# Slot attention of a four-layer model: three iterations written out, left keys repeated for row tiles

**Profile.** One profiled execution on the slowest core, in us unless ns is written; L12 is line 12 of the kernel. 1 busy time (PEld: TensorE's weight loads), 2 busy tenths in 40 slices (PEclk: granted clock), 3 DMA queues, 4 the chain that ended last, 5 costly groups with the idle time before them and its releaser, 6 DMA issues. The chain is left out here.

```text
span 2691.2 us, 34040 instructions
## 1 busy us (share of the span) xinstructions
PE 2070.2 (77%) x11672; PEld 1484.7 (55%) x11672; DVE 1287.6 (48%) x2467; ACT 749.8 (28%) x1807; POOL 271.1 (10%) x429
## 2 busy tenths in 40 slices
PE   4799699968979797608999999688882079996535
PEld 2588455542323233507999997577761068885412
DVE  5776322226463654501222222676665744444567
ACT  2355011112121212202233332365540023332243
POOL 0121011110000000051111111311120000000000
PEclk9799699988979898658999999899996589998767
DMA  2100100000000000256777774200000012210100
GB/s 77 59 1 1 35 0 0 0 0 4 0 0 0 0 0 5 72 217 246 300 301 299 301 300 155 79 1 1 1 1 0 0 63 75 79 71 6 33 0 32
DMA packets 48090, 189.67 MB, mean 70 GB/s; under 512 B 5747, under 2 KB 31707, under 8 KB 36844
## 3 DMA queue, kind: packets, MB, share of 16 engines
q0 software_dynamic: 14304, 131.08, 12.8%
q1 hardware_dynamic: 33684, 57.23, 6.1%
HBM read 171.72 MB, written 16.58 MB: 70 GB/s over the span
## 5 line engine op out<-in xcount | busy, mean ns | idle before, releaser
L1846 PEld LDWEIGHTS bank<-weights_b,expert_weights 128*128 128x128 f32 x2496 | 326.6, 193 | 16.0 <-issue 1.7
L1846 PE MATMUL bank<-weights_b,expert_weights 128*128 128x128 f32 x2496 | 331.4, 276 | 1.1 <-ACT weights_b L1877 1.1
L1906 DVE TENSOR_TENSOR weights_b<-weights_b,bank 128x128 f32<-128x128 f32 x312 | 89.6, 287 | 356.9 <-ACT weights_b L1888 353.7
L1888 ACT ACTIVATE weights_b<-bank 128x128 f32<-128x128 f32 x312 | 86.5, 277 | 295.3 <-PE bank L1846 291.9
L1365 PE MATMUL bank<-slot_attn,slot_values 128*128 128x512 f32 (+1 forms) x288 | 150.8, 627 | 0.0
L1123 PE MATMUL bank<-xn_feat,weights_b 128*128 x320 | 147.6, 605 | 3.9 <-DVEq L1257 3.9
L1365 PE MATMUL bank<-xn_feat,weights_a 128*128 128x512 f32 x288 | 141.7, 629 | 3.3 <-DVE slot_attn L1433 3.3
L1856 PE MATMUL bank<-xn_feat,weights_b 128*128 128x256 f32 x416 | 126.5, 386 | 7.7 <-DVE weights_b L1906 7.4
L1147 DVE TENSOR_TENSOR hidden<-silu,bank 128x512 f32<-128x512 f32 x40 | 27.5, 687 | 157.9 <-ACT silu L1141 156.9
L1365 PEld LDWEIGHTS bank<-xn_feat,weights_a 128*128 128x128 f32 x288 | 52.2, 195 | 89.6 <-issue 89.6
L1365 PEld LDWEIGHTS bank<-slot_attn,slot_values 128*128 128x128 f32 (+1 forms) x288 | 47.3, 189 | 97.8 <-issue 97.8
(11 more groups left out here) (453 smaller groups left out, 4128.9 us busy)
## 6 DMA issues: line engine op xcount, KB each, us to landing
weights_b<-in_L_gates SPq DMA_DIRECT2D x8, 2048.0 KB, 7.9
sorted_x<-weights_b SPq DMA_DIRECT2D x1, 4992.0 KB, 16.2
weights_b<-sorted_x SPq DMA_DIRECT2D x39, 128.0 KB, 8.7
sorted_y<-weights_b SPq DMA_DIRECT2D x39, 128.0 KB, 8.1
weights_a<-place_rows_wide SPq DMA_DIRECT2D x8, 512.0 KB, 3.6
x_tok<-in_x SPq DMA_DIRECT2D x1, 2048.0 KB
out_x<-x_tok SPq DMA_DIRECT2D x4, 512.0 KB, 2.9
consts<-in_consts SPq DMA_DIRECT2D x1, 1344.0 KB
```

Source lines behind the costliest of these rows:

```text
L1846: mm = pe.matmul(c.banks[m % 4][:, j * SG:(j + 1) * SG], w[:, o:o + P], xsT[:, p, k, :], start=(k == 0), stop=(k == KD - 1), skip_group_ch ...
L1888: act.activation(sg[:, m % 4, :], c.banks[m % 4][:, 0:SG], ACT.Silu).then_inc(s["silu_done"], 1)
L1906: dve.tensor_tensor(hT[:, m % 4, :], sg[:, m % 4, :], c.banks[m % 4][:, SG:2 * SG], ALU.mult).then_inc(s["h_ready"], 1)
```

**Starting point.**

| What | Value |
|---|---|
| Time, median of 3 runs | 2695.02 us (2694.74 to 2696.51) |
| The profiled execution's own time | 2692.94 us |
| Its span in the profile | 2691.2 us |
| Busy over the whole span | PE 77%, PEld 55%, DVE 48%, ACT 28%, POOL 10% |
| Preparation of keys and values before the slot iterations | about 587 to 610 us of the span |
| Slot iterations, first instruction to last slot update | 610.2 to 1050.9 us, 440.7 us |
| Last row of the first iteration's gates, of the second's | about 753 us, about 900 us |
| ScalarE table loads in the slot iterations | 9, 1283 ns each |
| One VectorE reciprocal of 128x512 in them | 3.35 us, 24 of them |
| One POOL operation of 128x256 on two inputs, just before | 612 ns |

**Task.**

```python
Pn = rmsnorm(P, input_norm_w)
k_proj, v_proj = Pn @ Wk.T, Pn @ Wv.T
for _ in range(3):
    q_proj = rmsnorm(slots, slot_norm_w) @ Wq.T
    scores = einsum('bkd,bmd->bkm', q_proj, k_proj) * SCALE
    attn = softmax(scores, axis=-2)                  # over the 1,024 slots
    attn = attn / (sum(attn, axis=-1, keepdims=True) + EPS)
    updates = einsum('bkm,bmd->bkd', attn, v_proj)
    slots = gru_cell(updates, slots, wih, whh, bih, bhh)
# gru_cell: r = sigmoid(xr + hr), z = sigmoid(xz + hz)
#           n = tanh(xn + r * hn), new = (1 - z) * n + z * h
```

**Patch.** The loop over iterations is written out as N = 12 chunk steps, taken in pairs; a pair is one batch element in one iteration. Between the gates of one pair stand mean squares, scores and column sums of the next pair, which belongs to the other batch element. The left 26 keys are kept four times, at rows 0, 32, 64 and 96, so that the left scores, weights and values stand on four groups of 32 rows; the left matmuls of the three gates stand one behind another, each from another group of rows and into another bank, and so do those of the two column sums. The two halves of the squares are added before the mean (one matmul in place of two); the squares of later iterations are formed on GpSimd, those of the first in the preparation. ScalarE's order becomes reset, update, candidate, two roots, reset, update, candidate, exponentials, and so on. Unchanged helpers (root, exponentials, sigmoids, the VectorE operations themselves) are left out below.

```diff
         mq = c.sb(ctx, "slot_keys", [P, KD, B * M])
+        ml = c.sb(ctx, "slot_keys_left", [P, KD, B, P])
         vw = c.sb(ctx, "slot_values", [P, B, 2, GRU])
         gb = c.sb(ctx, "gate_biases", [P, 6])
+        sq = c.xn[:, :].rearrange("p (c k n) -> p c k n", c=NC, k=KD)
+        slots = c.xnT
         with ExitStack() as prep:
-            layer1_prepare(c, prep, wq, wk, wv, wih, mq, vw, gb)
-        sq = c.xn[:, :].rearrange("p (c k n) -> p c k n", c=NC, k=KD)
-        rbc = c.sb(ctx, "slot_rstd", [P, NC, CH])
+            layer1_prepare(c, prep, wq, wk, wv, wih, mq, ml, vw, gb, sq)
+        rbc = c.sb(ctx, "slot_rstd", [P, 2, CH])
         ex = c.sb(ctx, "slot_scores", [P, 2, B * S])
...
+        R_, HN, Z_, XIN, SC = 0, 1, 2, 3, (4, 5)
+        N = ITERS * NC
+        def sl(k, n):
+            return slots[:, k, n % NC * CH:(n % NC + 1) * CH]
+        def of(n):
+            return n % NC // 2
+        def sums_bank(n):
+            return c.banks[6 + n % 2]
+                def mean(n):
+                    if n >= NC:
+                        pe.wait_ge(s["sq_ready"], n - NC + 1)
+                    if n >= 2:
+                        pe.wait_ge(s["d_read"], n - 1)
+                    pe.matmul(sums_bank(n)[:, :], c.const("mean256"), sq[:, n % NC, 0, :], start=True, stop=True
+                              ).then_inc(s["ms_ready"], 1)
+                def scores(n):
+                    b = of(n)
+                    if n:
+                        pe.wait_ge(s["e_done"], 2 * n)
+                    for j in range(2):
+                        for k in range(KD):
+                            mm = pe.matmul(c.banks[SC[j]][:, :], mq[:, k, b * M:b * M + P] if j == 0 else ml[:, k, b, :], sl(k, n),
+                                           start=(k == 0), stop=(k == KD - 1))
+                    mm.then_inc(s["scores_done"], 1)
+                def colsums(n):
+                    b = of(n)
+                    pe.wait_ge(s["wide_done"], n + 2)
+                    for q in range(2):
+                        pe.matmul(sums_bank(n + q)[:, :], rsb[:, b, 0, :], ex[:, 0, (n + q) % NC * CH:((n + q) % NC + 1) * CH],
+                                  start=True, stop=False)
+                    for q in range(2):
+                        rows_ = slice(32 * q, 32 * q + ML)
+                        mm = pe.matmul(sums_bank(n + q)[:, :], rsb[rows_, b, 1, :], ex[rows_, 1, (n + q) % NC * CH:((n + q) % NC + 1) * CH],
+                                       start=False, stop=True)
+                    mm.then_inc(s["d_ready"], 2)
+                def gates(n, m):
+                    b, g = of(n), 2 * n + m
+                    if m == 0:
+                        pe.wait_ge(s["attn_ready"], 2 * n + 2)
+                    cols = [slice(i * D + m * P, i * D + (m + 1) * P) for i in range(3)]
+                    for bank, i, free in ((R_, 0, s["r_done"]), (Z_, 1, s["z_done"])):
+                        if g:
+                            pe.wait_ge(free, g)
+                        for k in range(KD):
+                            pe.matmul(c.banks[bank][:, :], whh[:, k, cols[i]], sl(k, n), start=(k == 0), stop=False)
+                        pe.matmul(c.banks[bank][:, :], vw[:, b, 0, cols[i]], at[:, n % 2, 0, :], start=False, stop=False)
+                    if g:
+                        pe.wait_ge(s["xin_read"], g)
+                    pe.matmul(c.banks[XIN][:, :], vw[:, b, 0, cols[2]], at[:, n % 2, 0, :], start=True, stop=False)
+                    for i, (bank, ready) in enumerate(((R_, s["r_ready"]), (Z_, s["z_ready"]), (XIN, s["xin_ready"]))):
+                        rows_ = slice(32 * i, 32 * i + ML)
+                        pe.matmul(c.banks[bank][:, :], vw[rows_, b, 1, cols[i]], at[rows_, n % 2, 1, :], start=False, stop=True
+                                  ).then_inc(ready, 1)
+                    if g:
+                        pe.wait_ge(s["hn_read"], g)
+                    for k in range(KD):
+                        mm = pe.matmul(c.banks[HN][:, :], whh[:, k, cols[2]], sl(k, n), start=(k == 0), stop=(k == KD - 1))
+                    mm.then_inc(s["hn_ready"], 1)
+                mean(0)
+                scores(0)
+                mean(1)
+                scores(1)
+                colsums(0)
+                for n in range(0, N, 2):
+                    gates(n, 0)
+                    if n + 2 < N:
+                        mean(n + 2)
+                        scores(n + 2)
+                        mean(n + 3)
+                    gates(n, 1)
+                    if n + 2 < N:
+                        scores(n + 3)
+                    gates(n + 1, 0)
+                    if n + 2 < N:
+                        colsums(n + 2)
+                    gates(n + 1, 1)
+            @block.scalar
+            def _(act):
...
+                root(0)
+                root(1)
+                exps(0)
+                for n in range(0, N, 2):
+                    reset_update(n, 0)
+                    candidate(n, 0)
+                    if n + 2 < N:
+                        root(n + 2)
+                        root(n + 3)
+                    reset_update(n, 1)
+                    candidate(n, 1)
+                    if n + 2 < N:
+                        exps(n + 2)
+                    for m in range(KD):
+                        reset_update(n + 1, m)
+                        candidate(n + 1, m)
+
...
+                def attn(n):
+                    b = of(n)
+                    dve.wait_ge(s["d_ready"], n - n % 2 + 2)
+                    v = rd[:, n % 2, :]
+                    dve.tensor_scalar(v, sums_bank(n)[:, :], c.eps6, None, ALU.add).then_inc(s["d_read"], 1)
+                    dve.wait_ge(s["d_read"], n + 1)
+                    dve.reciprocal(v, v).then_inc(s["rd_done"], 1)
+                    dve.wait_ge(s["rd_done"], n + 1)
+                    for j in range(2):
+                        dve.scalar_tensor_tensor(out=at[:, n % 2, j, :], in0=ex[:, j, n % NC * CH:(n % NC + 1) * CH],
+                                                 scalar=rs[:, b, j:j + 1], in1=v, op0=ALU.mult, op1=ALU.mult
+                                                 ).then_inc(s["attn_ready"], 1)
+
...
+                for n in range(2):
+                    invert(n)
+                    scale(n)
+                maxima(0)
+                widen(0)
+                attn(0)
+                attn(1)
+                for n in range(0, N, 2):
+                    more = n + 2 < N
+                    candidate_in(n, 0)
+                    if more:
+                        invert(n + 2)
+                        scale(n + 2)
+                        invert(n + 3)
+                    candidate_in(n, 1)
+                    if more:
+                        scale(n + 3)
+                        maxima(n + 2)
+                    update(n)
+                    if more:
+                        widen(n + 2)
+                    candidate_in(n + 1, 0)
+                    if more:
+                        attn(n + 2)
+                    candidate_in(n + 1, 1)
+                    update(n + 1)
+                    if more:
+                        attn(n + 3)
+
+            @block.gpsimd
+            def _(pool):
+                for n in range(N - NC):
+                    v = sq[:, n % NC, :, :]
+                    pool.wait_ge(s["slots_done"], 2 * n + 2)
+                    pool.wait_ge(s["ms_ready"], n + 1)
+                    for k in range(KD):
+                        pool.tensor_tensor(v[:, k, :], sl(k, n), sl(k, n), ALU.mult).then_inc(s["squared"], 1)
+                    pool.wait_ge(s["squared"], KD * (n + 1))
+                    pool.tensor_tensor(v[:, 0, :], v[:, 0, :], v[:, 1, :], ALU.add).then_inc(s["sq_ready"], 1)
...
                     pe.wait_ge(s["evac"], n + 1)
+                if n == 2:
+                    pe.wait_ge(s["values_spread"], KD * B)
                 for k in range(KD):
-                    mm = pe.matmul(c.banks[n % 6][0:rr, 0:384], vT[:, k, b * M + j * P:b * M + j * P + rr],
+                    mm = pe.matmul(c.banks[n % 6][:, 0:384], vT[:, k, b * M:b * M + P] if j == 0 else vl[:, k, b, :],
                                    wih[:, k, half * 384:(half + 1) * 384], start=(k == 0), stop=(k == KD - 1))
                 mm.then_inc(s["job"], 1)
...
+            for n in range(NC):
+                h = c.xnT[:, :, n * CH:(n + 1) * CH]
+                dve.tensor_tensor(slot_sq[:, n, :, :], h, h, ALU.mult).then_inc(s["squared"], 1)
+                dve.wait_ge(s["squared"], n + 1)
+                dve.tensor_tensor(slot_sq[:, n, 0, :], slot_sq[:, n, 0, :], slot_sq[:, n, 1, :], ALU.add)
+
+        @block.gpsimd
+        def _(pool):
+            def spread(to, of):
+                for k in range(KD):
+                    for b in range(B):
+                        ins = pool.tensor_copy(to[:, k, b, :].rearrange("p (r m) -> p r m", r=4)[:, :, 0:ML],
```

(163 more changed lines are left out.)

**Forecast.** TensorE was taken to set the pace of the slot iterations: 283 us for twelve chunk steps plus exposed start and last updates, together 310 us, 130 less than 440.7; with 12 us taken off the gain, 2577 us, range 2556 to 2612.

**After the run.** Change in run time: -4.7%.

The changed kernel takes 2569.58 us (median; 2567.8 to 2572.03) against 2694.88 us for the kernel before: a ratio of 0.9533, 95% interval 0.9519 to 0.9546, 125.3 us less. The profiled execution has a span of 2566.0 us against 2691.2 us.

A forecast was written before the change was run, and what follows sets the result against it.

The forecast's parts named there:

- TensorE would pace the steady part: Slot iterations: one batch element's scores, sums and reciprocals lie under the other's gates, so TensorE should set the pace.
- three left matmuls on different row groups would take 1.2 us together: Left matmuls of 26 rows: on different row groups they overlap, as first-layer tiles did; three together taken as 1.2 us.
- a change of row group costs 0.1 us each way: TensorE: a 26-row matmul between full ones takes 1.05 us against 0.86, so each change costs about 0.1 us.
- 23.6 us for a chunk step: Slot iterations: 24 full matmuls, 20.6 us, plus two and a half tile groups, 3.0 us; twelve steps make 283 us.
- About 31 us before the first gates: Start of the slot iterations: the first pair's scores and sums stay exposed, about 31 us, 12 already in the sum.
- The last updates: End of the slot iterations: the last updates add 8 us.
- 12 us off for waits, table loads and GpSimd: Gain cut by 12 us for waits between in-order engines, some 15 more table loads, and GpSimd's squares disturbing VectorE.
- the stages behind would move by the same amount: Stages after the slot iterations: they move earlier by the same amount as the gain.
- The way to the other side: TensorE's in-order waits chain every pair, leaving the 44 us exposed: about 2715 us; slower by over 0.2% given 0.03.

**Why the prediction was right.**

The main cause of the 125.3 us: TensorE sets the pace of the slot iterations, and the change both takes work from it and takes away its waits. Two parts carry nearly all of it. With the left matmuls all put back on the same 26 rows the kernel took 2625.02 us, 55.4 more than the changed one. With the order of the kernel before put back, scores of all chunks first and then gates of all chunks, it took 2621.79 us, 52.2 more. With both put back it took 2683.07 us, 113.5 more, and the kernel before took 2694.04 us beside it (2685.60 to 2699.39). The order put back is not quite that of the kernel before: with it TensorE is idle about 10 us more than there (56.6 against 46.2 us in the slot iterations), mostly before the first gates. So the turns themselves give somewhat less than 52.2 us, and the cheaper left matmuls are the larger part.

- That TensorE would pace the steady part: right. It is busy 47.8 of the 48.9 us of a pair of chunks at a clock of 1.00, and two mean matmuls more in a pair lengthened it from 48.9 to 50.6 us, by just their own time.
- That three left matmuls on different row groups would take 1.2 us together, carried over from narrower tiles in the first layer: right. They overlap: from the first of them to the next matmul it is 1.06 us, as with one of them before (1.05), and 2.77 us when they are put on the same rows. The reading that a change of row group costs 0.1 us each way was too low: counted over a longer stretch a single one cost 1.25 us before, 0.2 us more each way than its own 0.86, and three together cost 1.3 us.
- 23.6 us for a chunk step, one chunk in one iteration: measured 48.9/2 = 24.5 us. Missing in the sum were the wait for the widened row sums, 1.15 us a pair, and 0.3 us a step of TensorE's own time (47.75/2 = 23.9 us), most of it the changes of row group. Over twelve steps the 0.85 us make some 10 us.
- About 31 us before the first gates: measured 27.6 us. The squares that stood there had moved into the preparation. The last updates were put at 8 us; from the end of the last matmul it is 5.7 us.
- 12 us off for waits, table loads and GpSimd: a lump sum, and it is partly luck that it covered the 10 us missing above, of which only about 5 are waits. The stage was forecast at 310 + 12 = 322 us and took 314.2 us; the total was forecast at 2577 us and measured at 2569.58 us. There were 13 more table loads (22 against 9), and they cost nothing to be seen: TensorE's waits list none on ScalarE. GpSimd's squares did disturb VectorE, but only in one place (below).
- That the stages behind would move by the same amount: they took 3.7 us more in the profiled execution after than in the one before, and between 1640 and 1646 us in the six profiled executions of this study, with the same code. That is as much as it varies anyway; no effect of the change on them is shown.
- The way to the other side, a chain of in-order waits that leaves the score part bare: it did not come. TensorE's waits for squares and scores fell from 23.7 us (4.0 of them before its first matmul) to 1.2 us.

One term was put at nothing: what the clock costs. Taking the turns away lengthened TensorE's busy time for the same matmuls from 290.1 to 309.0 us, since TensorE came out of the long waits of the score part at 1.2 GHz (four records in 3.78 us instead of 1.98); 18.9 of the 51.4 us that the stage grew are clock and 32.5 us are waits. And putting the left matmuls on the same rows cost 46 us of their own time and about 16 us in the full-height matmuls, 11.6 of them right behind the group, while 4.5 us of waits went away. The forecast counted neither; inside the whole sum they did no harm, because the pace had been taken from rows at full clock and the new stage has that clock in its steady part.

**What to carry to other kernels.**

When one stage alternates between a part that fills TensorE and a part that starves it, and a second independent item is there (here the other batch element), put the starved part of one under the full part of the other: here it gave back the waits and the clock that was lost in them. Leftover rows of at most 32 are worth repeating on four row groups if the matmuls can stand one behind another and go to different banks: here three then cost what one did. Read such a gain from the stage's own window and from the period of an instruction that comes once a round; here the rest of the kernel, with the same code, varied by 4 to 5 us, about as much as one of the terms.

**What the runs showed that was not expected.**

TensorE can lose its full clock while it is never idle. With the left matmuls of the three gates put on the same 26 rows, 2.77 us long, the four records behind them took 2.89 to 3.67 us instead of 1.98 us behind nine of the 24 groups, the longest wholly at 1.2 instead of 2.4 GHz; behind the other fifteen the clock stayed full. Windows of 50 and 60 us with TensorE busy throughout had a granted clock of 0.94, another of 50 us 1.00. With the same matmuls on three row groups, 1.06 us long, the clock was 1.00 from 650 to 900 us. The Trainium skill ("TensorE: Matmul & The Clock Gate", Part 1) says that how busy TensorE has been decides its clock. By busy time as the profile counts it, this trace does not agree: TensorE was busy without a gap before the clock fell. It had just worked on 26 rows in place of 128; whether that is the reason, and why it fell behind some groups only, was not measured.

VectorE's widening of the row sums, two operations of 128x128, took 2.09 us beside GpSimd's squares and 0.48 us without them, in the same run. Timeline of the changed kernel, second and last pair:

```profile
671.78 2.04 POOL L1577 TENSOR_TENSOR xn_tok<-xn_feat 128x512 f32<-128x512 f32 x2 [74.85 <-DVE xn_feat L1539]
...
671.81 2.09 DVE L1501 TENSOR_SCALAR slot_rsum_wide<-ones,slot_rsum 128x128 f32<-128x128 f32 x2
...
673.95 1.98 PE L1373 MATMUL bank<-slot_scores,slot_rsum_wide 128*128 128x512 f32 x4 [1.15 <-DVE slot_rsum_wide L1501]
```

```profile
867.47 0.48 DVE L1501 TENSOR_SCALAR slot_rsum_wide<-ones,slot_rsum 128x128 f32<-128x128 f32 x2
```

The two widenings lasted as long as the two GpSimd operations beside them (2.04 us), and TensorE waited 1.15 us for them: 4.6 us in four pairs. VectorE's next operation, on 128x512 with one operand in a PSUM bank, took its usual 0.74 us, with GpSimd's addition running beside it; so did the reciprocal beside the second chunk's squares, 3.35 us. The Trainium skill ("SBUF — State Buffer", Who interferes with whom) says that VectorE's `tensor_scalar` can take two ports, one pair of which GpSimd shares, and that the second to come waits for the whole instruction of the first. The widening agrees with that, at 2.09 against 0.48 us. Moving the squares away was not tried. The lengthening by itself costs nothing where TensorE comes later: with the left matmuls all on the same rows the widenings still took 2.09 us, and TensorE no longer waited for them in the steady part.
